# Experts' stage in beats of four pairs, down projections resident in SBUF

### What is the reference?

```python
x = x + xattn(layernorm(x), ctx, pos)       # 32 sequences of 64, 32 heads of 8, axial rope on q and k
h = layernorm(x)                            # 2048 tokens x 256
probs = softmax(h @ gate_weight.T)          # 64 experts
top_v, top_i = top_k(probs, 4)
top_v = top_v / top_v.sum(-1)
for each expert e:
    gate, up = split(h @ w1[e].T)           # 96 columns each
    x += combine[:, e] * ((silu(gate) * up) @ w2[e].T)
```

### Which lines change?

All 64 down projections are loaded into SBUF once, after attention, where buffers of the attention stage lay; the numbers of the experts lie in a partition beside them. A beat takes four pairs. For the first half block of a pair TensorE reads gate, up and down weights in place, by an expert number that it loads into registers; for the second half ScalarE copies gate and up weights and VectorE the down weights. VectorE copies each row's weight and destination out of the row buffer first, so that the buffer is free once the rows are transposed. TensorE signals once per two pairs and product (once per four for the hidden rows), and in attention once per group where it signalled twice. The function `quads` is `duos` with beats of four pairs, 24 of them in rounds of 6. Counts of the two attention signals are halved in their waits. The diff, cut; the headings with # name the engine.

```diff
-NG = 8
-NB = 8
-NW = 4
+QUADS = BLOCKS // 4
+NQ = 6
+ND = 3
+NY = 6
...
+        w2_all = sb("w2_all", [P, EXPERTS, DIM])
+        w2_sb = w2_all[0:INNER]
+        ids = w2_all[INNER:INNER + 1].rearrange("p e d -> p (e d)")[:, 0:SUBS].bitcast(I32).rearrange("p (h n) -> p h n", h=2)
...
+        xb = sb("xb", [P, ND, 2, ROW])
+        yb = sb("yb", [P, NY, DIM])
+        gu_now = sb("gu_now", [P, 4, 4 * INNER])
+        w2_now = sb("w2_now", [INNER, 4, DIM])
+        xbT = sb("xbT", [P, 4, 2, P])
+        hid = sb("hid", [P, 4, INNER])
+        hidT = sb("hidT", [INNER, 4, P])
+        tag_w = sb("tag_w", [P, NQ, 4])
+        tag_dest = sb("tag_dest", [P, NQ, 4], I32)
...
-        def duo_experts(engine, duo):
+        def experts_of(engine, h, quad):
             _, experts = nc.values_load_multi_w_load_instructions(
-                ids[0:1, bass.ds(duo * 4, 4)], (engine,), min_val=0, max_val=EXPERTS - 1,
+                ids[:, h, bass.ds(quad * 4, 4)], (engine,), min_val=0, max_val=EXPERTS - 1,
...
# sync queue
+            sp.wait_ge(x2_ready, TILES)
+            for k in range(4):
+                r = slice(k * (EXPERTS // 4), (k + 1) * (EXPERTS // 4))
+                sp.dma_start(w2_sb[:, r], w2_d.rearrange("e i d -> i e d")[:, r]).then_inc(w2_in, 16)
...
-                sp.dma_start(ids[:], rows_d.rearrange("(n r) c -> r n c", r=HALF)[0:1, :, COL_EXP].bitcast(I32)).then_inc(ids_in, 16)
+                for h in range(2):
+                    sp.dma_start(ids[:, h], rows_d.rearrange("(n h r) c -> h r n c", h=2, r=HALF)[h, 0:1, :, COL_EXP].bitcast(I32)).then_inc(ids_in, 16)
...
-            def load_rows(rnd, u):
-                if not isinstance(rnd, int) or rnd > 0:
-                    for j in range(2):
-                        n = (2 * u + j) % NB
-                        sp.wait_ge(y_scattered[n], ((rnd - 1) * (2 * NG // NB) + 2 * u // NB + 1) * 16)
-                sp.dma_start(xb[:, u], loads[bass.ds(rnd * NG + u, 1)].rearrange("g p j c -> (g p) j c")).then_inc(xb_in[u], 16)
-            def load_down(rnd, u):
-                duo = rnd * NG + u
-                experts = duo_experts(mybir.EngineType.SP, duo)
-                for j in range(2):
-                    n, b = (2 * u + j) % NB, duo * 2 + j
-                    reached(sp, y_done, (b - NB + 1) * 2)
-                    for h in range(2):
-                        sp.dma_start(w2_sb[:, n, h, :],
-                                     w2_d[bass.ds(experts[2 * j + h], 1)].rearrange("e i d -> (e i) d")).then_inc(w2_in[n], 16)
+            def load_rows(rnd, d):
+                duo = rnd * (2 * NQ) + d
+                reached(sp, xbT_done, duo - ND + 1)
+                alone(sp)
+                reached(sp, tags_ready, (duo - ND + 1) * 2)
+                alone(sp)
+                sp.dma_start(xb[:, d % ND], loads[bass.ds(duo, 1)].rearrange("g p j c -> (g p) j c")).then_inc(xb_in[d % ND], 16)
...
# GpSimd
-                    pool.wait_ge(yb_ready, rnd * (2 * NG) + (u + 1))
-                    alone(pool)
+                    if u % 2 == 0:
+                        pool.wait_ge(yb_ready, rnd * (2 * NQ) + (u // 2 + 1))
+                        alone(pool)
                     g.indirect_dma_start(
-                        res_d, bass.IndirectOffsetOnAxis(ap=xb[:, u // 2, u % 2, COL_DEST:COL_DEST + 1].bitcast(I32), axis=0),
-                        yb[:, u % NB, :], None, bounds_check=TOKENS * TOPK - 1, oob_is_err=False).then_inc(y_scattered[u % NB], 16)
+                        res_d, bass.IndirectOffsetOnAxis(ap=tag_dest[:, u // 4, u % 4:u % 4 + 1], axis=0),
+                        yb[:, u % NY, :], None, bounds_check=TOKENS * TOPK - 1, oob_is_err=False).then_inc(y_scattered[u % NY], 16)
...
# ScalarE
+            def turned_hidden(quad):
+                act.wait_ge(hT_done, quad + 1)
+                reached(act, y_done, quad * 2)
+                a.copy(hidT[:].rearrange("p j t -> p (j t)"), pp_hT[0:INNER, :]).then_inc(hidT_ready, 1)
+            def fetch_gate_up(quad, j, experts):
+                reached(act, gu_done, (quad - 1) * 2 + j // 2 + 1)
+                a.copy(gu_now[:, j, :], gu_sb[:, bass.ds(experts[j], 1)].rearrange("p e c n -> p (e c n)")).then_inc(gu1_ready, 1)
+            def gated(quad, s):
+                act.wait_ge(gu_done, quad * 2 + s + 1)
+                reached(act, hT_done, quad)
+                a.activation(hid[:, 2 * s:2 * s + 2, :],
+                             pp_gu[s][:, 0:4 * INNER].rearrange("p (j n) -> p j n", j=2)[:, :, 0:INNER], ACT.Silu).then_inc(silu_ready, 1)
+            def result(quad, u, rnd, s):
+                first = 4 * u + 2 * s
+                n = first % NY
+                act.wait_ge(y_done, quad * 2 + s + 1)
+                for k in range(n, n + 2):
+                    reached(act, y_scattered[k], (rnd * (4 * NQ // NY) + first // NY) * 16)
+                a.copy(yb[:, n:n + 2, :].rearrange("p n d -> p (n d)"), pp_y[s][:]).then_inc(yb_ready, 1)
+            def quad_beat(at):
+                new, mid, old = at(0), at(1), at(2)
+                if old:
+                    turned_hidden(old[0])
+                if new:
+                    experts = experts_of(mybir.EngineType.Activation, 1, new[0])
+                for s in range(2):
+                    if mid:
+                        gated(mid[0], s)
+                    if new:
+                        for j in range(2 * s, 2 * s + 2):
+                            fetch_gate_up(new[0], j, experts)
+                if old:
+                    for s in range(2):
+                        result(*old, s)
...
# VectorE
+            def fetch_down(quad, j, experts):
+                reached(dve, y_done, (quad - 1) * 2 + j // 2 + 1)
+                v.tensor_copy(w2_now[:, j, :], w2_sb[:, bass.ds(experts[j], 1)].rearrange("p e d -> p (e d)")).then_inc(w21_ready, 1)
+            def tags(quad, u, rnd, s):
+                d = 2 * u + s
+                pairs = slice(2 * s, 2 * s + 2)
+                reached(dve, yb_ready, (quad - 3) * 2)
+                reached(dve, hid_ready, (quad - NQ + 1) * 4)
+                dve.wait_ge(xb_in[d % ND], (rnd * (2 * NQ // ND) + d // ND + 1) * 16)
+                v.tensor_copy(tag_w[:, u, pairs], xb[:, d % ND, :, COL_W]).then_inc(tags_ready, 1)
+                v.tensor_copy(tag_dest[:, u, pairs], xb[:, d % ND, :, COL_DEST].bitcast(I32)).then_inc(tags_ready, 1)
+            def turned_rows(quad, s):
+                dve.wait_ge(xbT_done, quad * 2 + s + 1)
+                reached(dve, gu_done, (quad - 1) * 2 + s + 1)
+                v.tensor_copy(xbT[:, 2 * s:2 * s + 2].rearrange("p j c t -> p (j c t)"), pp_xT[s][:]).then_inc(xbT_ready, 1)
+            def hidden(quad, u, j):
+                dve.wait_ge(silu_ready, quad * 2 + j // 2 + 1)
+                dve.wait_ge(tags_ready, (quad + 1) * 4)
+                up = j % 2 * 2 * INNER + INNER
+                v.scalar_tensor_tensor(hid[:, j, :], pp_gu[j // 2][:, up:up + INNER], tag_w[:, u, j:j + 1],
+                                       hid[:, j, :], ALU.mult, ALU.mult).then_inc(hid_ready, 1)
+            def quad_beat(at):
+                new, mid, old = at(0), at(1), at(2)
+                if new:
+                    for s in range(2):
+                        tags(*new, s)
+                if old:
+                    experts = experts_of(mybir.EngineType.DVE, 1, old[0])
+                    for j in range(4):
+                        fetch_down(old[0], j, experts)
+                for s in range(2):
+                    if new:
+                        turned_rows(new[0], s)
+                    for j in range(2 * s, 2 * s + 2):
+                        if mid:
+                            hidden(mid[0], mid[1], j)
...
# TensorE
-                        if c == 1:
-                            m.then_inc(s_done, 1)
+                m.then_inc(s_done, 1)
...
-                        if j == PPG - 1:
-                            m.then_inc(av_done, 1)
+                m.then_inc(av_done, 1)
...
+            def turn_rows(quad, u, rnd, s):
+                d = 2 * u + s
+                pe.wait_ge(xb_in[d % ND], (rnd * (2 * NQ // ND) + d // ND + 1) * 16)
+                reached(pe, xbT_ready, (quad - 1) * 2 + s + 1)
+                for j in range(2):
+                    m = two_transposes(pp_xT[s][:, j * 256:(j + 1) * 256], xb[:, d % ND, j])
+                m.then_inc(xbT_done, 1)
+            def turn_hidden(quad):
+                reached(pe, hidT_ready, quad)
+                for j in range(4):
+                    pe.wait_ge(hid_ready, quad * 4 + (j + 1))
+                    m = t.transpose(pp_hT[0:INNER, j * P:(j + 1) * P], hid[:, j, :], ident)
+                m.then_inc(hT_done, 1)
+            def gate_up(quad, j, experts):
+                pe.wait_ge(xbT_ready, quad * 2 + j // 2 + 1)
+                reached(pe, hid_ready, (quad - 1) * 4 + (j // 2 + 1) * 2)
+                pe.wait_ge(gu1_ready, quad * 4 + (j + 1))
```

(263 more changed lines are left out.)

61 lines of the change are left out of this document (4 added, 57 removed).

### What does the profiler show before the change?

The page is one execution under the profiler, slowest core; times in us unless marked ns, Lnnn a source line. Parts: engine busy times, 40 slices in busy tenths (PEclk is TensorE's granted clock), DMA queues, the critical chain, the costliest instruction groups (busy, mean ns, idle before and its releaser), DMA issues.

```text
span 489.1 us, 14215 instructions
## 1 busy us (share of the span) xinstructions
PE 384.3 (79%) x3904; PEld 280.0 (57%) x3904; DVE 316.5 (65%) x1102; ACT 265.5 (54%) x775; POOL 239.3 (49%) x318
## 2 busy tenths in 40 slices
PE   4799897898998989978895029999898999999200
PEld 2467675676766667666674016766666666677000
DVE  3265788778788787887675715555555555665097
ACT  4465756566476564665432126767676666767100
POOL 3453335665466664567323523665555555656400
PEclk9998999799797997998755558999999999999755
DMA  7999824544145411011101147888888887776399
GB/s 211 338 336 288 257 97 151 174 156 162 65 156 172 156 49 49 27 44 46 45 21 44 68 146 231 267 251 267 262 268 257 262 248 239 223 208 183 107 412 361
DMA packets 68141, 89.26 MB, mean 183 GB/s; under 512 B 10741, under 2 KB 60680, under 8 KB 67088
## 3 DMA queue, kind: packets, MB, share of 16 engines
q1 hardware_dynamic: 54944, 64.69, 42.9%
q0 software_dynamic: 7680, 16.93, 9.4%
q10 hardware_dynamic: 5488, 7.28, 4.1%
HBM read 57.07 MB, written 35.98 MB: 190 GB/s over the span
## 4 chain that ended last, share of the span: by engine, by line
PE 34%; SPq 19%; issue 19%; DVE 16%; DMA 4%; POOL 3%; ACT 3%; POOLq 1%; DVEq 0%; ACTq 0%
PE bank L924 23%; SPq L377 11%; PE bank L928 5%; PE bank L956 5%; SPq L366 3%; SPq L283 3%; DVE shared L722 2%; POOL rstd L420 2%; DVE gu_sb L900 2%; DMA gu_sb<-res_d 1%; POOL rows_d L435 1%; DMA shared<-rows_d 1%; DVE gu_sb L908 1%; DVE gu_sb L904 1%; ACT shared L488 1%
## 5 line engine op out<-in xcount | busy, mean ns | idle before, releaser
L924 PE MATMUL bank<-shared 128*64 128x18 f32 (+2 forms) x2304 | 153.5, 300 | 1.7 <-DVE attn L808 0.7
L477 POOL DMA_INDIRECT res_d<-shared x96 | 94.3, 982 | 79.9 <-ACT shared L627 63.1
L924 PEld LDWEIGHTS bank<-shared 128*64 128x64 f32 (+1 forms) x2304 | 108.4, 143 | 36.3 <-issue 24.7
L435 POOL DMA_INDIRECT rows_d<-rows,slot_i x64 | 62.9, 984 | 78.7 <-DVE slot_i L856 65.3
L928 PE MATMUL bank<-const,shared 128*128 128x128 f32 x288 | 56.2, 308 | 32.7 <-DMA shared<-rows_d 22.5
L716 DVE TENSOR_REDUCE mx<-bank 128x8 f32<-128x512 f32 x64 | 43.7, 683 | 33.2 <-PE bank L924 33.2
L928 PEld LDWEIGHTS bank<-const,shared 128*128 128x128 f32 x288 | 33.3, 152 | 55.4 <-issue 49.0
L866 DVE COPY shared<-bank 128x256 f32<-128x256 f32 x96 | 36.5, 419 | 43.6 <-PE bank L928 43.6
L613 ACT COPY shared<-gu_sb 128x384 f32 x96 | 48.4, 507 | 29.8 <-DMA ids<-rows_d 16.0
L878 DVE SCALAR_TENSOR_TENSOR hid<-bank,shared,silu 128x96 f32<-128x96 f32 x96 | 30.0, 313 | 36.9 <-ACT silu L620 34.1
L924 PE MATMUL bank<-shared,hidT 96*64 96x256 f32 x384 | 50.4, 380 | 1.3 <-issue 1.0
(11 more groups left out here) (118 smaller groups left out, 584.4 us busy)
## 6 DMA issues: line engine op xcount, KB each, us to landing
shared<-in_w SPq DMA_DIRECT2D x192, 96.0 KB
rows_d<-blank SPq DMA_DIRECT2D x8, 1560.0 KB, 12.1
shared<-rows_d SPq DMA_DIRECT2D x48, 260.0 KB, 3.5
gu_sb<-in_gu SPq DMA_DIRECT2D x8, 1536.0 KB
gu_sb<-res_d SPq DMA_DIRECT2D x8, 512.0 KB, 12.2
gu_sb<-res_d ACTq DMA_DIRECT2D x8, 512.0 KB, 12.3
out<-gu_sb ACTq DMA_DIRECT2D x8, 256.0 KB, 8.4
x_all<-in_x SPq DMA_DIRECT2D x1, 1792.0 KB, 10.1
```

The source lines that it names most:

```text
L435: g.indirect_dma_start(rows_d, bass.IndirectOffsetOnAxis(ap=slot_i[:, q, k:k + 1], axis=0), rows[:, q, k, :], None).then_inc(scattered[q], 16)
L477: g.indirect_dma_start(res_d, bass.IndirectOffsetOnAxis(ap=xb[:, u // 2, u % 2, COL_DEST:COL_DEST + 1].bitcast(I32), axis=0), yb[:, u % NB ...
L924: return t.matmul(out, lhsT, rhs, start=start, stop=stop)
```

### How long did it take before?

| what | value |
|---|---|
| median of three runs | 487.41 us |
| profiled execution, its own time | 491.26 us |
| span of the profiled execution | 489.1 us |
| busy: TensorE (PE) / VectorE (DVE) / ScalarE (ACT) / GpSimd (POOL) | 384.3 / 316.5 / 265.5 / 239.3 us |
| weight loads of TensorE (PEld), beside PE | 280.0 us |
| 192 down weight loads (L377), 96 KB each | 18.9 MB of 89.26 MB moved |
| 48 row loads (L366), 260 KB each, median to landing | 3.5 us |

### What was expected?

TensorE's own work (3.12 us a beat) and the sync queue's issue of loads (mean beat 3.33 us) bound the experts' stage by turns; 487.4 - 10 - 4.5 + 2.5 + 2 + 2 = about 479 us, range 466 to 493.

### Did it help?

Faster: a run takes 0.96% less time than it did.

The kernel takes 483.02 us, the median of 12 runs, beside 487.36 us for the kernel before in as many runs: a ratio of 0.9904, with a 95% interval of 0.9878 to 0.993, or some 4.3 us less by the medians: faster, by about 1%. The profiled execution after is one of the longer ones (490.57 us, span 488.7 us): attention ended at 279.55 us in it and at 273.25 us in a later run with the same attention stage, so only the stretches behind attention are compared. TensorE's mean granted clock over the first 260 us, as a share of 2.4 GHz, was 0.88 in the one and 0.87 in the other, which does not explain the 6.3 us; their cause is open.

The account below looks back on a forecast made before the run.

Parts of the forecast that it names:

- worst case: Experts' stage: TensorE stands still for each of 48 number loads, 0.69 us each; about 508 us, 494 if half hidden; slower 0.24.
- Loads of down weights slowed the beat: Experts' stage: weight transfers off the sync queue, rows come in time; (3.33 - 3.12) x 48, about 10 us less.
- Fewer signals of TensorE, some 3 us: Experts' stage: fewer TensorE signals may give some 3 us more; no row prices them, a guess.
- The load of 6.3 MB delays the start by 2 to 3 us: Between attention and experts: weights load beside the last row scatters, whose landing (2.43 us) ends that path; adds 2 to 3 us.
- A last beat of four pairs leaves more scatters, about 2 us: End of the experts' stage: a last beat of four pairs leaves more scatters, adding about 2 us.
- The scatters, which the prediction kept hidden: Experts' stage: GpSimd's 96 scatters, 0.98 us each, stay hidden.
- Loads of expert numbers on TensorE, 2 us of a possible 6: Experts' stage: 48 loads cost some 6 us if a fifth of 0.69 us stays exposed; a third of it counted.
- One signal fewer per group in attention, 1 or 2 us: Attention: fewer signals of TensorE may give 1 or 2 us; no row prices them, a guess.

### Why the prediction held, and where its terms were off

The main cause of the gain is the experts' stage: it went from 164.8 to 149.7 us, 15.1 us, and the kernel kept 4.3 us (487.36 to 483.02, ratio 0.9904), because the load of all down weights, with a second small load of expert numbers, delayed the stage's start by 6.9 us, and GpSimd's last scatters ended 3.7 us further behind TensorE. The prediction said 479 us, faster, within 466 to 493: direction and range held, and the gain was about half of the 8.4 us forecast. That the sum came this close is partly luck: it missed 7.2 us of shorter beats (of which a wrong mechanism stood in for 3) and charged 2 us for register loads that cost nothing visible, and this made up for most of what it set too low, 4.4 us at the start, 1.7 us at the end and about 3 us of filling. Its price of 508 us for the worst case does not follow from its own terms, which give 487.4 - 10 - 4.5 + 2.5 + 2 + 33 = 510.4 us; nothing hung on it. Point by point:

- **Loads of down weights slowed the beat; without them the stage goes at TensorE's pace, about 10 us.** Right. With 176 of the 192 loads left out of the kernel before, and with them the sync queue's loads of expert numbers and TensorE's waits for the weights, the beat of two pairs went from a mean of 3.33 to 3.13 us, the stage got 10.5 us shorter, and that kernel took 0.9803 of the time before (0.9723 to 0.9882). The prediction put the cost on the sync queue's issuing. The traces bear that out: before, the queue issued without a single wait from 290 to 440 us, with 3.28 us from one row load to the next at 370 us; with the loads left out it waited 97.6 us for scatters between 300 and 440 us. No run kept the issuing and dropped the traffic.
- **Fewer signals of TensorE, some 3 us.** Wrong in mechanism. With 17 more signals a beat of four pairs put back, the beat stayed at 5.94 us and the ratio at 0.9907 against 0.9904. What the beat did gain, 3.12 x 2 - 5.94 = 0.30 us or 7 us over 24 beats, may come from beat starts: in the weight-load rows each start shows gaps of 0.39 and 0.18 us, and there is one start for four pairs where there was one for two. That the signals are not the cause is shown; that it is the starts, and not the waits of TensorE that became fewer with them, is read from those rows and not isolated by a run. The Trainium skill ("TensorE: Matmul & The Clock Gate", The cost: per-tile semaphore tail) has, behind a group of small products packed on the array, a tail that grows by 26.3 ns with each signal, which by estimate would be 17 x 26.3 ns = 0.45 us a beat if it added to the beat; the measured beat is the same to 0.01 us, so here it doesn't.
- **The stage's filling was not counted.** 24 beats of 5.94 us are 142.6 us of the stage's 149.7: 7.1 us of filling and draining. In the kernel before without most of its down loads 48 beats of 3.12 us leave 154.2 - 149.8 = 4.4 us. The difference, 2.7 us, is a remainder that no run isolated; 10.5 + 7.2 - 2.7 = 15.0 us gives the stage's gain because it is defined so. That a beat twice as long fills and drains more slowly may be one reason for it. The clock is a part: TensorE's granted clock was 0.50 (1.2 GHz) when the stage began and rose to 1.00 (2.4 GHz) about 297 us in the kernel before, 6.6 us after the first rows, and about 311 us in the kernel after, 9.5 us after them. At 0.50 the gate products come 0.32 us apart and at 1.00 0.16 us, so by estimate up to half of the 2.9 us more, 1.4 us, is the clock's.
- **The load of 6.3 MB delays the start by 2 to 3 us.** Right mechanism, size off: 6.9 us, from 15.07 to 21.95 us. Two landings of scattered rows now lie on the path, at 7.03 and 6.43 us, where the last took 2.43 us, and the first row load took 4.31 us where it took 3.04. Along the chain the 6.9 us are 0.85 us up to the issue of the last scatter, 4.0 us on its landing, 0.8 us for a second load of expert numbers (not the weights' doing) and 1.3 us on the row load. With the load cut to a quarter the last landing took 2.43 us, the start 15.53 us and the ratio was 0.9784. The prediction added a little to one landing; the DMA engines were in fact busy without a break from 276 to 300 us (a share of 1.09 on the profile's scale), and every transfer on the way to the first rows paid. It also left out that TensorE and VectorE wait for the whole load ahead of their first beat: its last part landed at 300.8 us, 0.6 us before the first rows, so by estimate quicker small transfers alone would have won about 0.6 us. The first product that reads these weights starts only at 316.2 us; letting it alone wait was not tried. The Trainium skill ("DMA: Bandwidth & Descriptors", Queues, rings and completion order) says that a DMA engine serves the queues it has work for in turn, packet by packet; the trace agrees as far as a scatter issued at 273.97 us landed at 281.0 us, late, but while the sync queue was still issuing the four loads that it had begun at 268.12 us (14.45 us for all four).
- **A last beat of four pairs leaves more scatters, about 2 us.** Right mechanism, 3.7 us. GpSimd takes 1.29 us a scatter, 5.15 us for the four of a beat of 5.94 us. The last beats are shorter, since no new rows are transposed in them, so it falls behind: twelve scatters follow one another from 443.66 us, and the final loads start 9.23 us after TensorE's last product, 5.57 before. The scatters, which the prediction kept hidden, come out at the end only. Two other runs with beats of four pairs show 9.26 and 8.86 us here, and the one other with beats of two pairs 5.17. The reason is read from the timeline and was not tried by a run of its own.
- **Loads of expert numbers on TensorE, 2 us of a possible 6, or up to 33 us if it stood still for each.** No cost shows. The trace has 47 of them from 310 us on, 0.335 us in the median, and from 320 to 400 us TensorE is busy for 80.00 of 80 us. The gap ahead of the gate products, where the first load of a beat lies, is 0.18 us, and it was 0.18 us before, when TensorE loaded no numbers.
- **One signal fewer per group in attention, 1 or 2 us.** Open. In single profiled executions attention ended at 273.25 and 272.53 us with the change's attention and at 275.35 and 274.69 us with the one before, but at 279.55 us in the profiled execution after, for a reason that no row shows; no run isolated it.

Behind attention the traces give -4.6 us, and the medians differ by -4.3 us. With attention open by some 2 us, that the two are so near proves little.

### What carries over to other kernels?

When weights are made resident to free a queue, ask when the one large load runs and what small transfers are then on the path: here it was put into the handover between two stages, where scatters, numbers and first rows were the path, and it cost some 6 of the 15.1 us gained. Ask also who waits for the whole of it, and whether the first beat has to. A longer beat was shorter per pair (0.30 us for four pairs), but with it came more time to fill and drain the stage (2.7 us, by estimate up to half of it the clock's) and a consumer left behind at the end (3.7 us); price all three. Fewer signals from TensorE were worth nothing in a stage where its products follow one another without a gap.

### What was not expected of the hardware?

Seventeen more signals in a beat of 5.94 us left it at 5.94 us. Loads of four registers on TensorE's queue, 0.335 us each, left no gap in its products. And a load of 6.3 MB stretched the landing of a scatter from 2.43 to 6.43 and 7.03 us, while a quarter of that load, over before the last scatter, left it at 2.43 us.
